# Pooling by diagonal tiles and four tile sums in a four-batch conditional block

**Profile.** The page is one execution under the profiler, slowest core; times in us unless marked ns, Lnnn a source line. Parts: engine busy times, 40 slices in busy tenths (PEclk is TensorE's granted clock), DMA queues, the critical chain, the costliest instruction groups (busy, mean ns, idle before and its releaser), DMA issues.

```text
span 542.4 us, 7267 instructions
## 1 busy us (share of the span) xinstructions
PE 529.3 (98%) x2612; PEld 438.6 (81%) x2614; DVE 330.8 (61%) x548; ACT 263.3 (49%) x484; POOL 258.1 (48%) x211
## 2 busy tenths in 40 slices
PE   7899999999999999999999999999999999999995
PEld 4688888888888788788888788888888788888984
DVE  6577234674675495676557388467368559434367
ACT  3556454443555472535356474335355657443343
POOL 2474445345444373444544457234544438654144
PEclk9899999999999999999999999999999999999999
DMA  5543343222224235113133322322222223220002
GB/s 150 157 155 123 103 135 99 79 77 79 79 79 144 80 106 152 31 64 120 61 127 118 107 79 77 117 79 78 79 77 79 80 78 129 102 79 2 1 1 79
DMA packets 44461, 49.33 MB, mean 91 GB/s; under 512 B 7301, under 2 KB 34185, under 8 KB 44425
## 3 DMA queue, kind: packets, MB, share of 16 engines
q1 hardware_dynamic: 43080, 47.29, 27.1%
q10 hardware_dynamic: 1344, 1.57, 0.9%
HBM read 46.76 MB, written 2.10 MB: 90 GB/s over the span
## 4 chain that ended last, share of the span: by engine, by line
PE 91%; DVE 3%; SPq 2%; POOL 1%; issue 1%; ACT 1%; DMA 0%; DVEq 0%; POOLq 0%; ACTq 0%
PE ps_hid L736 13%; PE ps_hid L737 13%; PE ps_hid L741 13%; PE ps_net L791 13%; PE ps_net L792 13%; PE ps_net L796 13%; PE ps_side L432 1%; PE ps_side L428 1%; PE ps_side L427 1%; PE ps_net L765 1%; PE ps_side L652 1%; PE ps_side L658 1%; PE ps_side L653 1%; POOL x3T L1566 1%; DVE prob L1243 1%
## 5 line engine op out<-in xcount | busy, mean ns | idle before, releaser
L1577 POOL TENSOR_TENSOR wi_lo<-raw_wi,wi_hi 128x512 fp32r<-128x512 f32 x80 | 107.9, 1349 | 229.7 <-ACT wo_hi L939 127.4
L1490 DVE SCALAR_TENSOR_TENSOR hid_lo<-ps_hid,hid_hi 128x512 fp32r<-128x512 f32 x160 | 109.8, 688 | 173.9 <-ACT hid_hi L958 173.3
L958 ACT ACTIVATE hid_hi<-ps_hid 128x512 fp32r<-128x512 f32 x160 | 95.3, 596 | 221.0 <-PE ps_hid L741 220.3
L736 PE MATMUL ps_hid<-x2T_hi,wi_lo 128*128 128x512 f32 (+1 forms) x332 | 126.0, 382 | 0.9 <-POOL wo_lo L1578 0.9
L737 PE MATMUL ps_hid<-x2T_hi,wi_hi 128*128 128x512 f32 (+1 forms) x332 | 125.2, 379 | 0.0
L791 PE MATMUL ps_net<-hid_hi,wo_hi 128*128 128x512 f32 x304 | 121.1, 398 | 0.0
L792 PE MATMUL ps_net<-hid_hi,wo_lo 128*128 128x512 f32 x304 | 118.8, 391 | 0.0
L1578 POOL TENSOR_TENSOR wo_lo<-raw_wo,wo_hi 128x512 fp32r<-128x512 f32 x80 | 107.1, 1339 | 0.0
L741 PE MATMUL ps_hid<-x2T_lo,wi_hi 128*128 128x512 f32 (+1 forms) x332 | 99.0, 379 | 0.0
L796 PE MATMUL ps_net<-hid_lo,wo_hi 128*128 128x512 f32 x304 | 93.8, 390 | 0.0
L736 PEld LDWEIGHTS ps_hid<-x2T_hi,wi_lo 128*128 128x128 f32 x332 | 62.4, 188 | 13.5 <-POOL wo_lo L1578 1.5
(11 more groups left out here) (287 smaller groups left out, 601.2 us busy)
## 6 DMA issues: line engine op xcount, KB each, us to landing
raw_wi<-in_L_cond_share_wi_dram SPq DMA_DIRECT2D x23, 512.0 KB, 3.7
raw_wo<-in_L_cond_share_wo_dram SPq DMA_DIRECT2D x23, 512.0 KB, 4.7
raw_wi<-in_L_cond_expert_wi_dram SPq DMA_DIRECT2D x16, 512.0 KB, 3.7
raw_wo<-in_L_cond_expert_wo_dram SPq DMA_DIRECT2D x16, 512.0 KB, 4.7
x_rows<-in_x_dram SPq DMA_DIRECT2D x3, 512.0 KB, 6.1
out_dram<-out_rows SPq DMA_DIRECT2D x6, 256.0 KB, 2.4
subj_w<-in_L_cond_weight_dram SPq DMA_DIRECT2D x4, 256.0 KB, 2.5
gate_w<-in_L_cond_gate_w_dram SPq DMA_DIRECT2D x1, 1024.0 KB, 5.8
```

The costliest lines, as they stand in the source:

```text
L736: mm(dst, wi_lo[:, w, k, c], x2T_hi[:, k, rows], start=(k == 0), stop=False)
L958: fn(hid_hi[:, ring(b, q)], ps_hid[:, ring(b, q)], ACT.Relu).then_inc(hid_hi_ready, 1)
L1490: v.scalar_tensor_tensor(out=hid_lo[:, ring(b, q)], in0=ps_hid[:, ring(b, q)], scalar=0.0, in1=f32(hid_hi[:, ring(b, q)]), op0=ALU.max, op ...
L1577: g.tensor_tensor(wi_lo[:, w], raw_wi[:, half % 2, :, c], f32(wi_hi[:, w]), ALU.subtract)
```

**Old kernel.**

| what | value |
| --- | --- |
| time, median of 3 runs | 544.21 us |
| time of the profiled execution | 544.15 us |
| its span | 542.4 us |
| TensorE (PE) busy | 529.3 us, 98% |
| VectorE (DVE) busy | 330.8 us, 61% |
| ScalarE (ACT) busy | 263.3 us, 49% |
| GpSimd (POOL) busy | 258.1 us, 48% |
| PE's share of the chain that ended last | 91% |
| DVE's share of that chain | 3% |

**Reference program.**

```python
x = x + adapter_layernorm(x, itok_B_0_8)        # two small products, layer norm
x = x + x @ W[itok_B_0_7].T + bias              # one 256x256 product
x = x + gated_ffns(x, itok_B_0_2)               # five relu(x @ wi) @ wo, 256 -> 1024 -> 256, softmax gates
# last layer, pt = itok_B_0_2 (0, 1 or 2 for each sequence)
scores = jnp.einsum('bsa,a->bs', jnp.tanh(x @ W1 + b1), v)
mask = where(pt == 0, l <= j, where(pt == 1, l >= j, l != j))
p = softmax(where(mask, scores[:, None, :], -1e30), axis=-1)
x = x + jnp.einsum('bjl,bld->bjd', p, x) / mask.sum(-1)
```

**Modification.** The products with probabilities off the diagonal tiles are replaced. A 128x128 tile of probabilities is built only on the diagonal. Every other tile that the mask leaves open has one weight for each row, exp(top of the row's own tile minus the row's maximum), and one sum over its columns for each tile; all four tile sums are made by one group of 8 products and brought in by one product for each row tile. The scans are bounded by the batch's type and two of the three maximum operations over the row go. In the last batch the scans and the scores go by halves, and the third batch's sums move to slot 32 of the loop.

```diff
-    GATE_SUM = {20: 0, 27: 1, 38: 2}
+    GATE_SUM = {23: 0, 27: 1, 38: 2}
-                  max=15, arg=16, exp=16, prob_hi=17, prob_lo=17, out=22)
+                  max=15, edge=16, exp=17, split=18, tsum=19, out=21)
+    LATE_TSUM = SLOTS - CH
-        rel_sign = sb("rel_sign", [P, R, S], BF16)
+        rel_sign = sb("rel_sign", [P, P], BF16)
 # TensorE
-                for l in score_tiles:
-                    ...
-                    for t in tiles:
-                        hi = prob_hi[:, l, t * P:(t + 1) * P]
-                        mm(out_bank(t, mode), hi, vh[:, l], start=(l == 0), stop=False)
-                        mm(out_bank(t, mode), hi, vl[:, l], start=False, stop=False)
-                    ...
-                    for t in tiles:
-                        last = mm(out_bank(t, mode), prob_lo[:, l, t * P:(t + 1) * P], vh[:, l], start=False, stop=(l == R - 1))
+            def tile_sums(i, final):
+                ...
+                for t in range(R):
+                    st = edge_st[:, t * P:(t + 1) * P]
+                    mm(tsum_bank(final), st, vh[:, t], start=(t == 0), stop=False)
+                    last = mm(tsum_bank(final), st, vl[:, t], start=False, stop=(t == R - 1))
+            def pooled(tiles, i, mode):
+                ...
+                for t in tiles:
+                    mm(out_bank(t, mode), prob_hi[:, f, tile_cols(t)], vh[:, t], start=True, stop=False)
+                    mm(out_bank(t, mode), prob_hi[:, f, tile_cols(t)], vl[:, t], start=False, stop=False)
+                ...
+                for t in tiles:
+                    mm(out_bank(t, mode), prob_lo[:, f, tile_cols(t)], vh[:, t], start=False, stop=False)
+                ...
+                for t in tiles:
+                    mm(out_bank(t, mode), wgt_st[:, f, tile_cols(t)], tsum[:, f], start=False, stop=True)
 # TensorE, after the loop
+                transpose_rows(0); pooled((0, 1), LATE, "late")
+                att_hidden(0); att_hidden(1)
+                for h in range(2):
+                    mm(rows[h], att_v_bc[:], attT[:, rows_half(h)], start=True, stop=True)
+                transpose_rows(1); score_columns(col, e_pe)
+                pooled((2, 3), LATE, "late")
+                tile_sums(B - 1, True)
+                keep_warm(WARM_OUT, ps_hid[:, 1])
 # ScalarE
-                    fn(prob[:, l], prob[:, l], ACT.Exp, bias=score_col[:, l:l + 1])           # four of 512
+                fn(edge[:], below_top[:], ACT.Exp)                                            # at the head of slot 16
+                fn(wgt[:, f, tile_cols(t)], max_row[:, tile_cols(t)], ACT.Exp, bias=w_bias[:, t:t + 1], scale=-1.0)
+                fn(prob[:, f, tile_cols(t)], prob[:, f, tile_cols(t)], ACT.Exp, bias=score_col[:, t:t + 1])
+                fn(tsum[:, int(final)], tsum_bank(final), ACT.Copy)
 # VectorE, the last batch
+                for h in range(2):
+                    prefix_scan(rows[h], rows_half(h), par_c[:, 4:5], ...)
+                    max_with_prefix(rows[h], rows_half(h), par_c)
+                suffix_scan(rows[1], ...); suffix_scan(rows[0], ...)
+                tile_tops(e_dve, e_act, 0, par_c)                                             # seven small operations
+                max_with_suffix(rows_half(0)); split_edge(e_dve, e_act, 0)
+                exponents(rows_half(0), 1)
+                max_with_suffix(rows_half(1)); exponents(rows_half(1), 1)
+                split_prob(0); late_divisors(1); split_tile_sums(e_dve, e_act, 0, True); split_prob(1)
 # GpSimd, after the loop
-                for n in range(NG - 1):
+                for n in range(NG - 2):                                                       # VectorE takes the third
```

More of the change, by code:

```diff
@@ L191, in cond_resid_program @@
         val_lo = sb("val_lo", [P, R, VW], F32R)
[L192 to L195, removed]
+        mask = sb("mask", [P, P], BF16)
+        shut = sb("shut", [P, R])
+        top_min = sb("top_min", [P, R])
+        top_max = sb("top_max", [P, R])
+        tile_top = sb("tile_top", [P, R])
+        below_top = sb("below_top", [P, R])
+        own_sel = sb("own_sel", [P, R])
+        own_top = sb("own_top", [P, 1])
+        w_bias = sb("w_bias", [P, R])
+        edge = sb("edge", [P, R])
+        EW = P + 1
+        edge_st = sb("edge_st", [P, R * EW], F32R)
+        tsum = sb("tsum", [P, 2, VW], F32R)
+        wgt = sb("wgt", [P, 2, S])
+        wgt_st = sb("wgt_st", [P, 2, S], F32R)
+        prob = sb("prob", [P, 2, S])
+        prob_hi = sb("prob_hi", [P, 2, S], F32R)
+        prob_lo = sb("prob_lo", [P, 2, S], F32R)
         den = sb("den", [P, R])
@@ L635, in attention @@
-                if 0 <= slot - C_SLOT["out"] < 2 and not final:
+                    pe.wait_ge(c_act.sem, c_act.at(i, "att"))
+                    (row,), col = score_banks(False)
+                    mm(row, att_v_bc[:], attT[:], start=True, stop=True).then_inc(c_pe.sem, 1)
+                    score_columns(col, c_pe)
+                if slot == (LATE_TSUM if i == LATE else C_SLOT["tsum"]):
+                    tile_sums(i, False)
+                if 0 <= slot - C_SLOT["out"] < 2 and i != LATE:
@@ L662, in last_pooled @@
[L662 to L690, removed]
+            def score_columns(col, pe_s):
+                for r in range(R):
+                    last = mm(col[:, r:r + 1], attT[:, r * P:(r + 1) * P], att_v[:], start=True, stop=True)
+                last.then_inc(pe_s.sem, 1)
+            def tile_sums(i, final):
+                pe_s, _, dve_s, n = c_steps(i, final)
+                _, vh, vl = c_buffers(final)
+                pe.wait_ge(dve_s.sem, dve_s.at(n, "edge_lo"))
+                if final:
+                    pe.wait_ge(e_pool.sem, e_pool.at(0, "val_lo1"))
+                for t in range(R):
+                    st = edge_st[:, t * P:(t + 1) * P]
+                    mm(tsum_bank(final), st, vh[:, t], start=(t == 0), stop=False)
+                    last = mm(tsum_bank(final), st, vl[:, t], start=False, stop=(t == R - 1))
+                last.then_inc(pe_s.sem, 1)
@@ new lines, in pooled @@
+            def pooled(tiles, i, mode):
+                final = mode == "final"
+                f, half = int(final), tiles[0] // 2
+                pe_s, _, dve_s, n = c_steps(i, final)
+                _, vh, vl = c_buffers(final)
+                part = str(half) if final else ""
+                pe.wait_ge(dve_s.sem, dve_s.at(n, "phi" + part if final else "tsum_lo"))
+                for t in tiles:
+                    if tiles[0] == 2 and mode == "loop":
+                        pe.wait_ge(dve_s.sem, dve_s.at(n, f"out{t - 2}"))
+                    mm(out_bank(t, mode), prob_hi[:, f, tile_cols(t)], vh[:, t], start=True, stop=False)
+                    mm(out_bank(t, mode), prob_hi[:, f, tile_cols(t)], vl[:, t], start=False, stop=False)
+                if final:
+                    pe.wait_ge(e_dve.sem, e_dve.at(0, f"plo{half}"))
+                for t in tiles:
+                    mm(out_bank(t, mode), prob_lo[:, f, tile_cols(t)], vh[:, t], start=False, stop=False)
+                if final:
+                    pe.wait_ge(e_dve.sem, e_dve.at(0, "tsum_lo"))
+                    pe.wait_ge(e_pool.sem, e_pool.at(0, f"wgt_lo{half}"))
+                else:
+                    pe.wait_ge(c_dve.sem, c_dve.at(n, "wgt_lo"))
+                for t in tiles:
+                    mm(out_bank(t, mode), wgt_st[:, f, tile_cols(t)], tsum[:, f], start=False, stop=True).then_inc(pe_s.sem, 1)
@@ L801, in batch @@
                     first_product(b, q, first, last)
-                    if not first and not (last and q >= C_SLOT["out"]):
+                    if not first and (not last or q < C_SLOT["out"] or q == LATE_TSUM):
                         stage_c(q, b - 1)
@@ L878, in attention @@
-                if 0 <= slot - C_SLOT["exp"] < R:
-                    l = slot - C_SLOT["exp"]
-                    act.wait_ge(act_s.sem, act_s.at(n, "score_col"))
-                    by = dve_s if l < R - 1 else pool_s
-                    act.wait_ge(by.sem, by.at(n, f"arg{l}"))
-                    fn(prob[:, l], prob[:, l], ACT.Exp, bias=score_col[:, l:l + 1]).then_inc(act_s.sem, 1)
+                    score_columns(c_pe, c_act, i, False)
+                if slot == C_SLOT["exp"]:
+                    act.wait_ge(c_dve.sem, c_dve.at(i, "max2"))
+                    for t in range(R):
+                        last = weight_exp(t, 0)
+                    last.then_inc(c_act.sem, 1)
+                    act.wait_ge(c_dve.sem, c_dve.at(i, "arg"))
+                    for t in range(R):
+                        last = prob_exp(t, 0)
+                    last.then_inc(c_act.sem, 1)
@@ new lines, in attention, with score_columns, edge_exp @@
+                if slot == (LATE_TSUM if i == LATE else C_SLOT["tsum"]):
+                    tile_sums_hi(c_pe, c_act, i, False)
+            def score_columns(pe_s, act_s, n, final):
```

(144 more changed lines are left out.)

249 lines of the change are left out of this document (116 added, 133 removed), and 5 rows, old and new, of the table e_dve.

**Predicted.** TensorE, busy 98% of the span, was taken to bound the loop, and VectorE the chain behind it. Sum: 544.2 - 4.8 (loop) - 6.0 (behind the loop) = 533.4 us, range 530.5 to 536.5.

**Outcome.** Change in run time: -1.7%.

| | kernel before | changed kernel |
| --- | --- | --- |
| time, median of 4 runs | 544.17 us (544.03 to 544.43) | 534.34 us (533.36 to 535.48) |
| ratio, 95% interval | | 0.9829 (0.9814 to 0.9844) |
| span of the profiled execution | 542.4 us | 532.6 us |

The change makes the kernel 1.7% faster, 9.8 us. The forecast was 533.4 us, with a range of 530.5 to 536.5.

What follows compares the result with a forecast made beforehand.

Steps and rivals of the forecast that it cites:

- the products taken from TensorE inside the loop: In the loop: the first two batches pool with 2 x 24 fewer products at 0.12 us each, 5.8 us less.
- the third batch's tile sums: In the loop: these sums move into it, 8 products at 0.12 us each, 1.0 us more.
- The strongest way to a slower kernel: Slots 15 to 19: engines wait in a ring, delaying hidden values over 3.6 us per batch; about 545 us, slower 0.02.
- The tail: Behind the loop: VectorE reaches the first divisor at about 531.1 instead of 537.07 us, 6.0 us earlier.
- The first scan: Behind the loop: no longer waits for four late products and both score rows; starts at 521.2 instead of 523.27 us.
- the last exponential of ScalarE: Behind the loop, after two more weight exponentials, two copies and the sums' copy: put at 530.2 us.
- giving the third addition to VectorE: Behind the loop, before the first scan: 0.75 us in place of 1.62 us, 0.9 us earlier.
- the products and score rows that it no longer waits for: Before the first scan: four late products and both score rows no longer hold it up; 1.2 us estimated.
- the last split of the probabilities: Between the last exponential and the first divisor: VectorE's split takes 0.8 us, from the half size of 0.69 us.
- behind the loop the chain runs through VectorE and not TensorE: After the loop: VectorE carries the chain, so the 32 products fewer on TensorE there pay nothing.

**Why the forecast held, and the step that missed.**

The kernel went from 544.17 to 534.34 us, ratio 0.9829 (0.9814 to 0.9844); 533.4 us had been forecast. Three differences make up the gap of about 1 us: the loop gained 0.35 us more than forecast, the part behind it 1.6 us less, and the start was 0.37 us shorter in the execution compared. The last has nothing to do with the change; that it shortened the gap is luck.

**The main cause is the products taken from TensorE inside the loop.** The forecast took 2 x 24 products at 0.12 us, 5.8 us, less 1.0 us for the third batch's tile sums, which move into the loop: 4.8 us. By the traces, read at VectorE's split of the hidden values that ends each batch, the changed kernel gained 2.94 us in each of the two batches during which the batch before is pooled, and lost 0.85 us in the last; with 0.12 us from the first batch that is 5.15 of the 9.8 us. With 48 products of that shape put back, and nothing else changed, the kernel took 540.44 instead of 534.34 us, and the loop 5.67 us longer. That VectorE and GpSimd have less to do gave at most 0.33 us there: in the kernel with the products put back they still had less to do, and its loop was 0.52 us longer than before the change, of which the third batch's sums are 0.85 us.

**The strongest way to a slower kernel did not come.** It was that the small steps between the engines (tops, a tiny exponential, edges, sums, their copy) hold back the hidden values. The leads of the second and third batch are equal to the 24 products, to 0.06 us, so nothing of such a wait shows in the time of the slots.

**The tail was forecast 6.0 us shorter and came 4.39 us shorter** (the time from the loop's last hidden split to the first divisor of the fourth batch, 21.58 us before, 17.19 us after). The first scan came 2.00 us earlier than before (7.78 us after the last split before, 5.78 us after), and from the first scan to the first divisor it took 2.39 us less. The first scan was forecast 5.7 us after the last split, and the last exponential of ScalarE 14.7 us after it; that one ended after 14.98 us (524.95 - 509.97):

```profile
524.27 0.68 ACT L927 ACTIVATE prob<-prob,score_col 128x128 f32<-128x128 f32 x2
```

Inside the time up to the first scan one term was too large: giving the third addition to VectorE was taken as 0.9 us, and given back to GpSimd alone it moved the first scan by 0.49 us, since VectorE was still busy with its own addition. The first scan came where it was forecast because the rest, the products and score rows that it no longer waits for, gave 1.5 us where 1.2 had been estimated; that the two errors nearly cancel is luck as well. Of the 4.39 us only this addition was put back; that the rest is due to the earlier start of the scans and to the smaller operations behind them is read from the two timelines and not shown by a run.

**The step that missed is the last split of the probabilities** (a cast to the high part and a subtraction for the low part), sized at 0.8 us from a 512-column subtraction of 0.69 us, with nothing else between it and the first divisor. From the end of the last exponential to the first divisor it took 2.21 us instead of 0.9. Over 256 columns the cast took 0.78 us and the subtraction 0.91 us, 1.69 us in all; and VectorE reached it 0.26 us late, as the first half's subtraction had taken 0.90 us. GpSimd's timeline in the changed kernel shows what stood beside them:

```profile
523.39 1.59 POOL L1704 TENSOR_TENSOR norm<-norm,x_rows 128x256 f32<-128x256 f32 x2
525.12 0.72 POOL L1700 TENSOR_TENSOR wgt_st<-wgt,wgt_st 32x256 fp32r<-32x256 f32 x1
525.92 1.62 POOL L1704 TENSOR_TENSOR norm<-norm,x_rows 128x256 f32<-128x256 f32 x2
```

With GpSimd's work of that stretch cut to one column, the same cast took 0.29 and the same subtraction 0.43 us, together the 0.8 us of the forecast with their gaps: the size was right for a quiet GpSimd. The trace of the kernel before had the warning in its last split, where the subtraction of 512 columns took 1.11 us beside GpSimd's additions, and not the 0.69 us that was used; the cast ahead of it was not slowed there (0.42 us, and 0.40 us where GpSimd was idle):

```profile
535.66 3.46 POOL L1647 TENSOR_TENSOR norm<-norm,x_rows 128x256 f32<-128x256 f32 x4 [2.46 <-ACT norm L1044]
```

```profile
535.58 0.42 DVE L1248 CAST prob_hi<-prob 128x512 fp32r<-128x512 f32 x1
536.03 1.11 DVE L1253 TENSOR_TENSOR prob_lo<-prob,prob_hi 128x512 fp32r<-128x512 f32 x1
```

The Trainium skill has it as a rule of sharing: "GPSIMD Engine Reference", section 1, Specifications, says that GpSimd's interfaces to the on-chip memory are shared with VectorE and contend with instructions that have two inputs there or run in a two-port mode. The trace agrees for the subtraction, which has two such inputs (0.91 against 0.43 us), and in the changed kernel the cast was slowed as well (0.78 against 0.29 us).

**Beside it stood a second limit that the forecast did not have.** It took the end as VectorE's alone. TensorE's granted clock is 1.00 from 519 to 529 us before the change, and 0.50 from 519 to 524 us after it. Its timeline in the changed kernel:

```profile
516.86 1.05 PE L670 MATMUL ps_hid<-att_v,attT 64*128 64x1 f32 x8
519.42 0.58 PE L699 MATMUL ps_net<-val_hi,prob_hi 128*128 128x258 f32 x1 [1.51 <-ACT norm L980]
...
522.25 0.42 PE L683 MATMUL ps_net<-wi_hi,edge_st 128*128 128x258 f32 x1
522.47 0.42 PE L684 MATMUL ps_net<-wi_lo,edge_st 128*128 128x258 f32 x1
...
523.54 2.61 PE L607 MATMUL ps_hid<-zeros 128*128 128x512 bf16 x6
...
526.72 0.40 PE L711 MATMUL ps_side<-tsum,wgt_st 128*128 128x258 f32 x2
```

It stood still for 1.51 us behind eight one-column products, then ran at 1.2 GHz: the sums follow one another after 0.21 us instead of 0.12, and the six filler products, meant to keep the clock up, last 2.61 us. The products for the first divisor stand behind them and end at 527.12 us, while VectorE is done at 526.94 us. So by 0.2 us the end was TensorE's, with VectorE's slow split just behind it. The Trainium skill, "TensorE: Matmul & The Clock Gate", section "What's actually happening", gives these two levels, 1.2 and 2.4 GHz, and the trace agrees with its two spacings. Why the clock fell is not shown. With seven more fillers in that stand-still (and GpSimd's late work cut to one column) it fell all the same, and with the third addition given back to GpSimd the products behind the same stand-still still followed one another after 0.12 us. The forecast's statement that behind the loop the chain runs through VectorE and not TensorE, so that the products taken out there pay nothing, was therefore too simple: VectorE waited 0.22 us for TensorE in the end. It also counted 32 of those products and left out the fourth batch's own, 24 more.

The two limits hide each other. GpSimd's late work cut to one column, alone, gave 0.34 us of the tail, the six fillers left out, alone, 0.18 us, both together 1.39 us (17.19 to 15.80 us). With both away the tail is 5.78 us shorter than before, against 6.0 us forecast; that closes the gap but for 0.2 us, and the last exponential ended 0.27 us later than forecast. The start, 0.37 us, differs from one execution to the next (below).

**What to carry to other kernels.**

Where TensorE is full, removed products pay their spacing at once and can be counted from two neighbouring rows of the chain; work taken from the other engines gave at most 0.33 us there. Behind the loop, size VectorE's operations by rows that have the same neighbours on GpSimd (here 1.11 and not 0.69 us), not by their length alone, and ask whether TensorE could be at half clock there. Where one removal gives almost nothing, look at who stands just behind, and take both away together.

**What the runs showed of the hardware.**

In the tail VectorE was slowed by GpSimd by a factor of two and more: a cast of 128x256 took 0.29 us beside GpSimd's one-column operations and 0.78 us where most of it stood beside an operation on only 32 partitions; a subtraction took 0.43 us and 0.91 us beside an addition of 128x256.

Filler products did not pay where the clock had fallen before them: six of 512 columns took 2.61 us in the changed kernel, and 1.47 us where seven more had stood ahead of them and the clock was back. With the six in place the products for the first divisor ended 17.15 us after the last hidden split, and with the six left out 15.77 us after it, though those products then ran at half the rate (0.21 us apart instead of 0.12).

The times of the changed kernel spread over 2 us (533.36 to 535.48). One trace of each kernel puts such a spread at the start, where the changed kernel and its variants are alike. The first hidden split came at:

| kernel | granted clock, 10 to 15 us | 15 to 20 us | first split, us |
| --- | --- | --- | --- |
| GpSimd's late work cut, no filler | 1.00 | 1.00 | 26.32 |
| products put back | 1.00 | 1.00 | 26.64 |
| changed | 0.88 | 0.77 | 27.18 |
| GpSimd's late work cut, seven more fillers | 0.80 | 0.85 | 27.51 |
| third addition given back | 0.77 | 0.89 | 27.53 |
| before | 0.81 | 0.84 | 27.55 |
| no filler | 0.58 | 0.74 | 28.21 |
| GpSimd's late work cut | 0.66 | 1.00 | 28.45 |

(The last one also had 0.76 from 20 to 27 us, the others 1.00.) Where the clock was at half for longer, the loop began later, by up to 2.1 us. That is more than any experiment moved the tail of the changed kernel (1.39 us at most), and so the tails were read between two marks of one trace. Why the clock falls at the start in some executions and not in others was not tried.
